# A graph layer's second stage: the 0/1 matrix by ScalarE in f32, and the sums by f32 products without a three-part split

**Profiler page.** One profiled execution on the slowest core, in us unless ns is written; L12 is line 12 of the kernel. 1 busy time (PEld: TensorE's weight loads), 2 busy tenths in 40 slices (PEclk: granted clock), 3 DMA queues, 4 the chain that ended last, 5 costly groups with the idle time before them and its releaser, 6 DMA issues.

```text
span 1230.4 us, 27375 instructions
## 1 busy us (share of the span) xinstructions
PE 877.6 (71%) x8658; PEld 512.3 (42%) x8658; DVE 823.1 (67%) x1621; ACT 532.1 (43%) x1111; POOL 765.5 (62%) x724
## 2 busy tenths in 40 slices
PE   0001199899699999498760898888888788888821
PEld 0001044344344444244440565555555565565510
DVE  7399999999899999895040566566556655555521
ACT  0001188788588888486220343333333333333300
POOL 2400068286288888373657777777777777777731
PEclk9999999999799999699565799999999999999955
DMA  8100066566366677265113887777777777777620
GB/s 268 27 0 30 19 198 204 180 208 203 128 206 210 222 222 225 93 192 175 45 10 28 249 238 216 220 217 216 204 208 219 213 209 214 212 210 207 191 58 6
DMA packets 126760, 202.95 MB, mean 165 GB/s; under 512 B 27949, under 2 KB 41104, under 8 KB 126608
## 3 DMA queue, kind: packets, MB, share of 16 engines
q1 hardware_dynamic: 103442, 182.31, 44.4%
q0 software_dynamic: 22368, 19.74, 10.7%
q10 hardware_dynamic: 896, 0.20, 0.1%
HBM read 114.65 MB, written 87.51 MB: 164 GB/s over the span
## 4 chain that ended last, share of the span: by engine, by line
PE 38%; POOL 28%; issue 15%; DVE 11%; DMA 5%; ACT 2%; SPq 1%; DVEq 0%; POOLq 0%; ACTq 0%
POOL shared L683 23%; PE bank_pair L1355 11%; PE bank_pair L1361 8%; PE bank_pair L1332 5%; PE bank_pair L1349 4%; POOL out_dram L688 3%; PE bank_pair L1342 2%; DMA shared<-table,idx 1%; PE bank_pair L1409 1%; DVE shared L941 1%; DVE shared L939 1%; PE bank_pair L1377 1%; PE bank_pair L1397 1%; POOL shared L643 1%; PE bank_pair L1382 1%
## 5 line engine op out<-in xcount | busy, mean ns | idle before, releaser
L683 POOL DMA_INDIRECT shared<-table,idx x392 | 393.3, 1003 | 126.7 <-issue 114.6
L638 POOL TENSOR_TENSOR n_xh<-nx,n_row 128x512 f32<-128x512 f32 x98 | 125.6, 1281 | 200.4 <-DVE hot L1157 179.4
L1218 DVE TENSOR_TENSOR shared<-bank_pair,shared 128x256 f32<-128x256 f32 x98 | 41.6, 424 | 186.1 <-ACT shared L836 186.1
L754 ACT ACTIVATE n_hid<-bank_pair,b1c 128x512 f32<-128x512 f32 x196 | 133.7, 683 | 36.5 <-PE bank_pair L1361 36.5
L1355 PE MATMUL bank_pair<-n_hid,w2d 128*64 128x512 f32 x392 | 147.9, 632 | 0.3 <-ACT n_hid L754 0.3
L832 ACT COPY shared<-bank_pair 128x512 f32<-128x512 f32 x98 | 57.5, 586 | 200.1 <-PE bank_pair L1401 199.0
L1397 PE MATMUL bank_pair<-shared 128*64 128x64 f32 x1568 | 116.0, 229 | 18.2 <-DVE shared L1199 13.2
L1361 PE MATMUL bank_pair<-n_hT,w1s 64*128 64x512 f32 x392 | 114.5, 662 | 12.3 <-ACT n_hT L769 12.3
L1397 PEld LDWEIGHTS bank_pair<-shared 128*64 128x64 f32 x1568 | 102.5, 142 | 27.2 <-issue 18.6
L1414 PE MATMUL bank_pair<-shared,w1x 128*128 128x512 f32 x196 | 110.8, 648 | 0.7 <-ACT shared L832 0.7
L1409 PE MATMUL bank_pair<-w2d,shared 128*128 128x64 f32 x784 | 110.0, 284 | 0.0
(11 more groups left out here) (300 smaller groups left out, 1612.1 us busy)
## 6 DMA issues: line engine op xcount, KB each, us to landing
shared<-table SPq DMA_DIRECT2D x99, 288.0 KB, 2.8
table<-n_row SPq DMA_DIRECT2D x98, 288.0 KB, 3.1
out_dram<-shared SPq DMA_DIRECT2D x99, 256.0 KB, 2.0
nx<-in_x_dram SPq DMA_DIRECT2D x98, 256.0 KB, 3.0
out_dram<-n_out SPq DMA_DIRECT2D x98, 256.0 KB, 2.0
shared<-out_dram SPq DMA_DIRECT2D x98, 256.0 KB
shared<-window_dst SPq DMA_DIRECT2D x98, 128.0 KB
shared<-table,idx POOLq DMA_INDIRECT x392
```

The source lines that it names most:

```text
L638: nc.gpsimd.tensor_tensor(n_xh[t % BB][:].rearrange("p (i o) d -> p i (o d)", o=2), nx[t % BB][:].rearrange("p (i o) d -> p i (o d)", o=2) ...
L683: pool.indirect_dma_start(out=rows[t % GB][:, i, :], out_offset=None, in_=T_words, in_offset=bass.IndirectOffsetOnAxis(ap=idx[:, i, t:t + ...
L754: nc.scalar.activation(n_hid[:, half], N_HID[half][:], ACT.Relu, bias=b1c[:]).then_inc(n_hid_set, 1)
```

**Timings so far.**

- median of 3 runs: 1227.4 us (1225.19 to 1235.14)
- the profiled execution's own time, and its span: 1232.12 us, 1230.4 us
- busy over the span: PE 877.6, DVE 823.1, ACT 532.1, POOL 765.5 us
- the second stage's stretch from 850 to 1150 us (57 chunks), busy: PE 250.36, DVE 171.03, ACT 112.79, POOL 230.26 us
- gathers issued in that stretch: 229
- granted TensorE clock in that stretch: 0.98
- chain that ended last, whole span: PE 38%, POOL 28%, issue 15%, DVE 11%
- chain that ended last, from 950 to 972 us: only L683 of POOL and issue

**Task.**

```python
h = jnp.maximum(_layernorm(x, axis=-1), 0.0)
def mlp(x):
    return jax.nn.relu(x @ W1 + b1) @ W2 + b2
m_ij = mlp(jnp.concatenate([h_i, h_j], axis=-1))
m_ji = mlp(jnp.concatenate([h_j, h_i], axis=-1))
out = h + segment_sum(m_ij, i, N) + segment_sum(m_ji, j, N)
return x + out
```

**Change tried.** The 0/1 matrix of the sums is made by ScalarE in f32: the square of node minus target, in four pieces of 128 columns, and then ReLU of one minus it, in one instruction. VectorE only negates the target numbers of the chunk (128x4). ScalarE copies the messages from PSUM to SBUF in f32, once; the three-part split is gone, and each sum is one f32 product in place of three in bf16. The matrices of the second stage lie in tiles that the first stage no longer needs.

```diff
-        hot = [sb(f"hot{u}", [P, TILES, P], BF16) for u in range(4)]
+        hot = [sb(f"hot{u}", [P, TILES, P], BF16) for u in range(2)]
...
+        e_far = piece(TILES * P)
+        e_dst = [sb(f"e_dst{u}", [P, TILES]) for u in range(2)]
+        e_msg = [piece(TILES * D).rearrange("p (t d) -> p t d", d=D) for _ in range(2)]
+        e_hot = [a.rearrange("p (t q) -> p t q", q=P) for a in (n_hT[:], n_mT[:], n_hid[:, 0], n_hid[:, 1])]
...
@@ ScalarE, edge_slot
-                    nc.scalar.copy(e_part[1 - u][:, 0], messages(1 - u)).then_inc(e_part_set, 1)
-                    act.wait_ge(e_rest_set, t)
-                    nc.scalar.copy(e_part[1 - u][:, 1], e_rest.rearrange("p (t d) -> p t d", d=D)).then_inc(e_part_set, 1)
+                    nc.scalar.copy(e_msg[1 - u], messages(1 - u)).then_inc(e_msg_set, 1)
+                if live:
+                    act.wait_ge(e_dst_set, t + 1)
+                    need(act, e_hot_set, t)
+                    for i in range(TILES):
+                        nc.scalar.activation(e_far[:, i * P:(i + 1) * P], node_row[:], ACT.Square, bias=e_dst[u][:, i:i + 1]).then_inc(e_far_set, 1)
+                    act.wait_ge(e_far_set, t * TILES + TILES)
+                    need(act, e_sum_made, t - 3)
+                    nc.scalar.activation(e_hot[v].rearrange("p t q -> p (t q)"), e_far, ACT.Relu, bias=ones[:, 0:1], scale=-1.0
+                                         ).then_inc(e_hot_set, 1)
@@ VectorE, edge_slot
-                    need(dve, e_sum_made, t - 3)
-                    vec.tensor_tensor(hot[v][:], each(dl_slot[:, :, bass.ds(t, 1)].rearrange("p t o -> p (t o)"), P),
-                                      node_row[:].unsqueeze(1).to_broadcast([P, TILES, P]), ALU.is_equal).then_inc(e_hot_set, 1)
-                if older:
-                    dve.wait_ge(e_part_set, t * 2 - 1)
-                    need(dve, e_split_set, t - 1)
-                    vec.tensor_tensor(e_rest, E_MSG[1 - u][:, 0:TILES * D], e_part[1 - u][:, 0].rearrange("p t d -> p (t d)"),
-                                      ALU.subtract).then_inc(e_rest_set, 1)
+                    need(dve, e_far_set, (t - 1) * TILES)
+                    vec.tensor_scalar(e_dst[u][:], dl_slot[:, :, bass.ds(t, 1)].rearrange("p t o -> p (t o)"), -1.0, None, ALU.mult
+                                      ).then_inc(e_dst_set, 1)
...
-                if older:
-                    dve.wait_ge(e_rest_set, t)
-                    dve.wait_ge(e_part_set, t * 2)
-                    vec.tensor_tensor(e_part[1 - u][:, 2].rearrange("p t d -> p (t d)"), e_rest,
-                                      e_part[1 - u][:, 1].rearrange("p t d -> p (t d)"), ALU.subtract).then_inc(e_split_set, 1)
@@ TensorE, edge_slot
-                    need(pe, e_rest_set, t - 2)
+                    need(pe, e_msg_set, t - 2)
...
-                    pe.wait_ge(e_split_set, t - 1)
+                    pe.wait_ge(e_msg_set, t - 1)
                     pe.wait_ge(e_hot_set, t - 1)
...
-                        for part in range(PARTS):
-                            last = mm(to[:, half, i * D:(i + 1) * D], hot[(v + 2) % 4][q, i, :], e_part[u][q, part, i, :],
-                                      start=(part == 0), stop=(part == PARTS - 1))
+                        last = mm(to[:, half, i * D:(i + 1) * D], e_hot[(v + 2) % 4][q, i, :], e_msg[u][q, i, :], start=True, stop=True)
```

More of the change, by code:

```diff
@@ L260, in gnn_layer @@
         e_hid = piece(TILES * P)
-        e_rest = piece(TILES * D)
-        e_part = [piece(PARTS * TILES * D // 2, BF16).rearrange("p (i t d) -> p i t d", i=PARTS, d=D) for _ in range(2)]
+        e_far = piece(TILES * P)
+        e_dst = [sb(f"e_dst{u}", [P, TILES]) for u in range(2)]
+        e_msg = [piece(TILES * D).rearrange("p (t d) -> p t d", d=D) for _ in range(2)]
+        e_hot = [a.rearrange("p (t q) -> p t q", q=P) for a in (n_hT[:], n_mT[:], n_hid[:, 0], n_hid[:, 1])]
         e_out = [piece(R * D) for _ in range(2)]
@@ L389, in gnn_layer @@
         e_hotT_set = sem("e_hotT_set")
+        e_dst_set = sem("e_dst_set")
+        e_far_set = sem("e_far_set")
         e_hot_set = sem("e_hot_set")
@@ L396, in gnn_layer @@
         e_msg_made = sem("e_msg_made")
-        e_part_set = sem("e_part_set")
-        e_rest_set = sem("e_rest_set")
-        e_split_set = sem("e_split_set")
+        e_msg_set = sem("e_msg_set")
         e_eq_set = sem("e_eq_set")
@@ L1204, in edge_slot @@
                 live = not isinstance(t, int) or t < NCH
-                older = not isinstance(t, int) or 1 <= t <= NCH
                 if not isinstance(t, int) or t + 1 < NCH:
```

**After the run.** The edit saved 1.3% of the run time.

The changed kernel takes 1213.5 us, the median of 4 runs (1212.69 to 1213.71), against 1229.5 us of the kernel before (also 4 runs, 1225.19 to 1235.14). The ratio is 0.987, with a 95% interval of 0.9834 to 0.9905. The profiled span went from 1230.4 to 1212.0 us.

The account below looks back on a forecast made before the run. GpSimd's gathers and their issue were taken to bound the second stage, about 5.26 us a chunk, with the added TensorE and ScalarE work fitting in. The sum was 1227.4 - 11 = 1216 us, range 1200 to 1250 us.

Parts of the forecast that it names:

- The gathers pace the stage, and TensorE has slack: Second stage: four gathers of 1.003 us with 0.3 us between make 5.2 us a chunk; TensorE's slack is 0.8 us.
- The f32 passes: TensorE, second stage: 16 f32 passes replace 24 bf16 products, 1.1 us in all, 0.6 us more, within 0.8 us slack.
- passes without overlap: Strongest opposing case, TensorE: 16 x 0.14 = 2.2 us, 0.95 us more a chunk, 93 us over 98 chunks, ending at 1320 us.
- ScalarE's new work: ScalarE, second stage: four squares and one ReLU, 1.8 us, replace a 0.4 us cast; about 3.4 of 5.26 us busy.
- A gather that begins inside the comparison is held up: GpSimd's gathers, second stage: one beginning inside VectorE's compare took 1.35 us instead of about 0.95.
- The size: 11 us: Second stage: up to 0.2 us saved a chunk, 20 us over 98 chunks; 11 us counted, as remaining VectorE work collides.
- The two subtractions of the split: VectorE, second stage: two subtractions of 0.42 us each go, neither on the path.

**Why the prediction was right, and which term was too small.**

The forecast was 1216 us, 11 us under the kernel before; measured were 1213.5 us, 16.0 us under it (its median over four runs is 1229.5 us). The main cause is the one forecast: GpSimd's gathers pace the second stage, and they were held up by a VectorE comparison that the change moves to ScalarE. In the kernel before, 62 gathers began while it ran and lasted 18.5 us too long in sum. With the change, the 392 gathers lost 20.0 us of busy time (393.3 to 373.3 us) and none of the idle time before them (126.7 us in both).

- *The gathers pace the stage, and TensorE has slack.* Right. A chunk went from 5.26 to 5.00 us, which is four gathers of 0.95 us and four pauses of 0.30 us. Against 45.9 us in 57 chunks, TensorE waits for gathered rows 8.6 us in 60.
- *The f32 passes, estimated at 1.1 us since 64-row passes overlap in pairs, fit into the slack of 0.8 us.* Right: 16 passes take 1.11 us instead of 0.53 us. It was closer than it looked, as the slack was counted against a chunk of 5.26 us and the chunk then shrank. TensorE's own path is 4.83 us, 0.17 us under the gathers' 5.00 us. By the forecast's own terms it would have been 5.26 - 0.8 + 0.6 = 5.06 us, a little over them; the forecast did not compare the two. TensorE's busy time rose by less, from 4.39 to 4.83 us a chunk. That the gathers could use their full saving was therefore partly luck. With every f32 sum done twice the chunk took 5.77 us and the kernel 1278.7 us, so passes without overlap would indeed have made the kernel slower.
- *ScalarE's new work, estimated at 1.8 us, fits.* Right: it took 1.28 and 0.72 us, and ScalarE is busy 204.93 of 300 us.
- *A gather that begins inside the comparison is held up.* Right, and shown from both sides. With only the comparison moved to ScalarE, split and bf16 products left alone, the kernel took 1216.5 us, against 1231.4 us of the kernel before in the same rounds. With the old comparison put back on VectorE for nobody to read, the changed kernel rose to 1221.5 us and its gathers by 8.7 us. An equal comparison with one input in PSUM held up none of the 42 gathers that began inside it; with both inputs in SBUF it held up 26 by 0.26 us on average.
- *The size: 11 us, as the remaining VectorE work still collides.* This term was too small, and it was a choice: nothing worked out the 11 from the up to 20 us that contention could give back. The gathers' mean came down to 0.952 us, nearly the floor of 0.94, and the full 20 us went out of them. What remains on VectorE collides little: the one comparison left (0.48 us, 128x512, with a per-partition number) cost 1.9 us in all.
- *The two subtractions of the split go too, and neither is on the path.* Right for the path, but the second reads two tensors in SBUF and could hold up gathers as well. With only the comparison moved, it was running at the start of 21 gathers that lasted 3.6 us too long in sum.

The Trainium skill ("SBUF — State Buffer", section "Who interferes with whom") states that VectorE shares one SBUF read and one write port with GpSimd, as an exclusive lock, and that a VectorE instruction with two SBUF inputs contends with a GpSimd instruction that reads SBUF. Where VectorE comes first, this case agrees: the surplus of a gather is what is left of the comparison, less 0.13 us (0.57 us left, 0.44 us too long), and a PSUM input takes it away. The section also says that the lock is held for the whole instruction by whichever engine issues first. With a gather first, this case doesn't show that: in the run with the comparison put back on VectorE, 70 comparisons began 0.2 to 0.95 us behind the start of a gather that still ran, and they took 0.68 us on average, the same as the 14 that began while none ran. The section also counts a VectorE instruction with one tensor input among those that contend, where it runs in a two-port mode. If the comparison left on VectorE runs in that mode, which no run here shows, it should hold up gathers too, and it does: 15 that began inside it were 0.13 us too long. The same section says that an earlier probe showed such two-tensor instructions not stalling DMAs issued by GpSimd. For these gathers, which read their indices from SBUF, the measurement says otherwise, and it decides.

The parts of the change don't add up, because they change how many gathers meet the comparison. Put back on VectorE in the changed kernel, it cost 8 us and not 16. Dropping the split alone, with the comparison still on VectorE, took 11.7 us from the gathers. In the kernel before, 62 gathers began inside the comparison (18.5 us too long in sum), half of them 0.13 us behind its start. With the split dropped it was 35 (6.6 us), and 33 (6.3 us) with the comparison put back. What is not settled is what sets this number. Before, TensorE waited for the gathers in nearly every chunk, so VectorE's instructions kept step with them; afterwards the two drift past each other. That this sets how often they meet is argued, not shown: no run moved the comparison alone in time.

**What to carry to other kernels.**

Where GpSimd's indirect DMAs pace a stage, look at the spread of their durations and at what VectorE ran when the long ones began; a VectorE instruction off the critical path can set the pace. Such an instruction is worth moving to ScalarE even at three times the engine time (2.0 us there for 0.67 us on VectorE); one input in PSUM took the delay of the gathers away as well, though that run was not shown to be faster. After a change that speeds up the pacing engine, measure the slack of the next one again: here it went from 0.8 to 0.17 us.

**What was not expected of the hardware.**

- How much a VectorE instruction costs the gathers depends on when it runs: the same comparison was worth 18.5 us of gather time in the kernel before and 6.3 us when put back, at the same length and count.
- A gather that had already begun did not slow the comparison: 0.68 us whether a gather ran or not.
- With little slack, the start of the second stage seems to become sensitive to TensorE's granted clock; no run set the clock by itself. The granted clock over the stretch from 675 to 735 us had a mean of 0.89 of full speed (2.4 GHz) in the changed kernel and of 0.68 with the idle comparison that reads PSUM, so TensorE was at its lower level (1.2 GHz) for longer there. GpSimd idled 6.7 us more.
